# A language-model block on one core: small steps of three norms moved between VectorE, GpSimd and ScalarE

## Chip, cores and metric
The kernel runs on one core of a Trainium2 chip (trn2). The metric is the device time of one execution in microseconds (us); less is better. Engines: PE is TensorE, DVE is VectorE, ACT is ScalarE, POOL is GpSimd, SP is SyncE, which only issues DMAs here.

## What is computed
64 sequences of 128 tokens, model width 256, float32. Cut to what matters, the reference is:

```python
x = take(quantised_table, ids)                     # rows of 256, four tiers of tokens
x = layernorm(x, eps=1e-5)                         # no weight
x = x + mixer(rms(x, norm1_w))                     # first norm in front of it
    # proj = x @ in_proj_w.T -> zgate, u, B, C, dt; conv of 4 taps and silu on u, B, C;
    # scan over 128 steps: z = (z + d*(B u - A y)) / (1 + d*d*A); y = y + d*z; out = y . C
    # (y + D_skip*u) * silu(zgate) @ out_proj_w.T + out_proj_b
h = gelu(rms(x, norm2_w) @ fc1_w.T + fc1_b)        # second norm; 256 -> 1024
h2 = x + h @ fc2_w.T + fc2_b + residual of the block
x3 = layernorm(h2)                                 # third norm
y = dequantised(round(x3 / s) @ weight_int8.T) * weight_scale + bias + h2
    # s from max |x3| over everything, so all of x3 must be known first
```

## The kernel before
The program has three parts. The first reads the table and finds the tiers' maxima; the third quantises and multiplies by the int8 weights, once the maximum of |x3| is known. The change lies in the second, which takes some 1190 of the 1425 us.

The second part works on 16 groups of 4 sequences (G = 4, 512 tokens), in turns. In turn g three groups are under way (`turns`, L1137): group g is in its first stage (norm, projections, start of the scan), p = g - 1 in its second (scan's keys and scores, output projection), m = g - 2 in its third (MLP with FC1, GELU, FC2, and the third norm). Turns 0 and 1, 15, 16 and 17 leave stages out; turns 2 to 14 are one loop. Each engine has its own list of steps in a turn (`pe_turn`, `act_turn`, `dve_turn`, `pool_turn`), carried out strictly in that order; semaphores join the engines. So a step that waits holds up everything behind it on its engine.

The names in the order in which a group meets them:
- `dve_quantise` (L531, L534) and `dve_row_stats` (L541, L544): the rows of group g + 1 and their mean and variance. `pool_norm_factors` (L553 to L568) makes 1/sigma of layer norm and rms in one. `dve_rms_rows` (L578) writes the first norm's rows `xr`; TensorE transposes them (L591), ScalarE copies them to `xT` (L600).
- `pe_small` (L614), `act_small_in`, `dve_conv_small` (L655), `dve_d` (L667), `sp_replicate`: B, C and the step width d, written to DRAM and read back replicated. `act_rep` (L722) makes `X`, the recurrence's factors; `dve_bc` the normalised B and C; `dve_bk` (L733) the scaled B.
- `pool_recurrence` (L747, L749): 64 steps of two operations of 128x32, with the norm factors of the next group and the third norm's factor after 32 of them. It waits for `X` and for the previous group's keys, since these read `Gs`.
- `act_squares` (L756) waits for the last step of the recurrence and stands in ScalarE's list behind GELU 1 of the next turn. `dve_keys` (L770 to L812) follows, then the reciprocal L815 and the queries. TensorE's scores (L928), VectorE's masks (L939), TensorE's outputs (L949), skip (L956) and gate (L963), output projection (L974).
- `pe_u` and `pe_z` (both L604), `act_u_tap0` (L837), `dve_conv_u` (L851), `act_silu_u` (L863): the wide projections and their convolution. z of tile f takes the PSUM bank of u of tile f, so it waits for the convolution of that tile.
- `dve_layer_norm` (L907) and `dve_x2` (L982): the mixer's result added to the normed rows, `xl`. `act_sum_squares` (L992) sums its squares, `dve_rms` (L998 to L1014) takes 1/sqrt by a seed and three Newton steps on 128x4 values, `act_rms_rows` (L1025) scales the rows in the next turn, TensorE transposes them (L1031), ScalarE copies (L1037), then FC1 (L1049), GELU (L1059), FC2 (L1068).
- `pool_residual` (L1078, L1082): first in GpSimd's turn, two additions of 128x1024 for group m. `dve_h2` (L1090), `dve_stats3` and `dve_mean3` (L1099 to L1107), `pool_rstd3` (L1113, L1115), `dve_max3` (L1124 to L1129): third norm's rows, into the reciprocal's buffer `rm`, and the running maximum of their amount.

## Time and profile before

| | |
|---|---|
| median of 3 runs | 1426.91 us (1425.46 to 1430.06) |
| the profiled execution | 1426.78 us; span 1424.9 us |
| granted TensorE clock, mean | 0.95 of full speed |
| TensorE / VectorE / ScalarE / GpSimd busy | 81 / 81 / 53 / 57% |
| second part | some 179 to 1368 us |

The span is from the first to the last instruction. In a row of the timeline the first number is the start and the second the length, both in us; neighbouring rows of one engine may overlap by 0.1 us, since the next operation begins while the last one drains.

### The profile page before, as it was taken

The page shows a single profiled execution, that of the slowest core. Times are in us where ns is not written, and L with a number is a line of the kernel's source. Part 1 is how long each engine was busy: PE and PEld are TensorE (multiplying, and loading weights), DVE is VectorE, ACT ScalarE, POOL GpSimd, SP SyncE. Part 2 cuts the span into 40 slices and gives each one's busy share as a digit, 9 for nine tenths or more (in the row PEclk, how much of TensorE's full clock was granted, in tenths as well). Part 3 has the DMA queues.
Part 4 walks back from the last instruction along what each step waited for, and adds up shares of the span by engine and source line. Part 5 has one row for each costly group of instructions (what it writes and reads, how often), then busy time and mean ns, then how long its engine had stood idle before and what let it go on. Part 6 is the DMA issues. An engine that isn't in the chain of part 4 may idle for free. (4 is left out here: it accounts for less than half of the span.)

```text
span 1424.9 us, 25541 instructions
## 1 busy us (share of the span) xinstructions
PE 1153.5 (81%) x7199; PEld 763.8 (54%) x7206; DVE 1149.6 (81%) x2087; ACT 756.3 (53%) x1108; POOL 814.2 (57%) x2326
## 2 busy tenths in 40 slices
PE   0595034299898989898989899998989898989766
PEld 0353022257575757574747565665657575757444
DVE  4899934688988988888888888888888987788267
ACT  4667343446556464637373737383746455551247
POOL 7870017575858576675757575757575758570100
PEclk9999996599999999999999999999999999999889
DMA  9999500000000000101010100000000000000015
GB/s 364 408 407 424 210 17 17 17 18 18 18 17 23 11 27 6 33 0 33 0 33 4 29 10 23 16 18 17 17 17 17 17 17 18 17 17 1 0 45 192
DMA packets 62069, 92.22 MB, mean 65 GB/s; under 512 B 9102, under 2 KB 55011, under 8 KB 57555
## 3 DMA queue, kind: packets, MB, share of 16 engines
q1 hardware_dynamic: 58386, 82.10, 16.2%
q0 software_dynamic: 3072, 8.39, 1.5%
q10 hardware_dynamic: 576, 1.31, 0.2%
q8 instruction: 16, 0.26, 0.1%
q14 instruction: 19, 0.15, 0.0%
HBM read 81.29 MB, written 10.49 MB: 64 GB/s over the span
## 5 line engine op out<-in xcount | busy, mean ns | idle before, releaser
L747 POOL TENSOR_TENSOR stp<-Gs,X 128x32 f32<-128x32 f32 x1024 | 286.1, 279 | 274.0 <-ACT X L722 174.1
L749 POOL TENSOR_TENSOR Gs<-Gs,stp 128x32 f32<-128x32 f32 x1024 | 287.0, 280 | 80.0
L604 PE MATMUL bank<-xT,w_in 128*128 128x512 f32 x512 | 245.4, 619 | 31.0 <-DVE uT L851 31.0
L1049 PE MATMUL bank<-mT,w_fc 128*128 128x512 f32 x512 | 244.2, 616 | 2.0 <-ACT mT L1037 2.0
L1068 PE MATMUL bank<-w_fc,gl 128*128 128x256 f32 x1024 | 243.0, 381 | 0.0
L1068 PEld LDWEIGHTS bank<-w_fc,gl 128*128 128x128 f32 x1024 | 191.0, 190 | 59.3 <-issue 32.5
L604 PEld LDWEIGHTS bank<-xT,w_in 128*128 128x128 f32 x512 | 95.0, 195 | 142.6 <-issue 89.1
L837 ACT ACTIVATE uT<-bank,cols 128x512 f32<-128x512 f32 x64 | 47.8, 775 | 214.0 <-DVE sz L963 191.4
L1049 PEld LDWEIGHTS bank<-mT,w_fc 128*128 128x128 f32 x512 | 99.5, 200 | 99.7 <-issue 95.0
L851 DVE SCALAR_TENSOR_TENSOR uT<-bank,cols,uT 128x500 f32<-128x500 f32 (+1 forms) x192 | 134.6, 734 | 15.3 <-ACT uT L837 13.0
L339 DVE TENSOR_TENSOR peak<-ring,peak 128x1536 f32<-128x1536 f32 (+2 forms) x67 | 115.3, 1721 | 19.7 <-ACT ring L242 18.1
L1059 ACT ACTIVATE gl<-bank,cols 128x512 f32<-128x512 f32 x128 | 84.8, 685 | 82.3 <-PE bank L1068 73.0
L242 ACT ACTIVATE ring<-ring 128x3072 f32<-128x3072 f32 (+3 forms) x35 | 90.8, 2598 | 51.2 <-DMA ring<-in_table 51.2
L974 PE MATMUL bank<-w_out,sz 128*128 128x256 f32 x512 | 114.2, 382 | 0.0
L974 PEld LDWEIGHTS bank<-w_out,sz 128*128 128x128 f32 x512 | 97.9, 191 | 20.2 <-issue 7.5
L939 DVE TENSOR_TENSOR MT<-bank,causal 128x512 f32<-128x512 f32 x128 | 79.4, 683 | 34.2 <-PE bank L928 34.2
L863 ACT ACTIVATE uT<-uT 128x512 f32<-128x512 f32 x64 | 40.3, 630 | 123.7 <-DVE uT L851 123.3
L815 DVE RECIPROCAL rm<-rm 128x1024 f32<-128x1024 f32 x16 | 104.7, 6545 | 0.0
L280 PE MATMUL bank<-ts,hot 4*128 4x256 f32 x128 | 60.4, 649 | 40.4 <-ACT hot L253 38.9
L226 POOL DMA_INDIRECT h<-in_table,ids x64 | 80.0, 1250 | 19.5 <-issue 19.2
L722 ACT ACTIVATE X<-d_rep,cols 128x512 f32<-128x512 f32 x64 | 73.0, 1195 | 9.0 <-DMA d_rep<-d_rows 9.0
L280 PEld LDWEIGHTS bank<-ts,hot 4*128 4x128 f32 x128 | 39.8, 326 | 57.6 <-ACT hot L253 48.5
(171 smaller groups left out, 1924.8 us busy)
## 6 DMA issues: line engine op xcount, KB each, us to landing
ring<-in_table SPq DMA_DIRECT2D x32, 1536.0 KB, 20.8
d_rep<-d_rows SPq DMA_DIRECT2D x128, 64.0 KB, 2.7
out<-res SPq DMA_DIRECT2D x16, 512.0 KB, 2.9
b_rep<-bc_rows SPq DMA_DIRECT2D x128, 32.0 KB, 1.8
c_rep<-bc_rows SPq DMA_DIRECT2D x128, 32.0 KB, 1.8
w_fc<-in_w_fc SPq DMA_DIRECT2D x2, 1024.0 KB, 8.7
w_in<-in_w_in ACTq DMA_DIRECT2D x1, 1088.0 KB, 5.2
h<-in_table,ids POOLq DMA_INDIRECT x64, 9.8
```

The source lines that it names most:

```text
L242: act.activation(ring[n % RING][0:np_, 0:nr, :], ring[n % RING][0:np_, 0:nr, :], ACT.Abs) \
L280: last = pe.matmul(pair_bank[n % (2 * SETS)][:, r * D:(r + 1) * D], hot4[:, q % 2, (b % 4) * P:(b % 4 + 1) * P], ts4[:], start=True, stop= ...
L339: return dve.tensor_tensor(acc, ring[t][0:np_, r0:r0 + nr, :], acc, ALU.max)
L604: last = pe.matmul(dst, w_in[:, k, c0:c1], xT[:, k, :], start=(k == 0), stop=(k == KD - 1))
L747: pool.tensor_tensor(stp[:], Gs[:, t, ::-1, :], X2[:, t, :, :], ALU.mult).then_inc(rec.sem, 1)
L749: pool.tensor_tensor(Gs[:, t + 1, :, :], Gs[:, t, :, :], stp[:], ALU.add).then_inc(rec.sem, 1)
L815: dve.reciprocal(rm[:], rm[:]).then_inc(inverted.sem, 1)
L851: dve.scalar_tensor_tensor(acc[:, :, i:], ps[:, :, 0:LEN - i], c("u_tap", f * TAPS + TAPS - 1 - i), acc[:, :, i:], ALU.mult, ALU.add).then ...
L974: last = pe.matmul(sbk[n][:, (j % 2) * D:(j % 2 + 1) * D], sz[:, f, j * LEN:(j + 1) * LEN], w_out[:, f, :], start=(f == 0), stop=(f == UT ...
L1049: last = pe.matmul(pj[n % 4][:, :], w_fc1[:, k, n * P:(n + 1) * P], mT[:, k, :], start=(k == 0), stop=(k == KD - 1))
L1059: act.activation(gl[n % LEAD][:], pj[n % 4][:, :], ACT.Gelu_apprx_tanh, bias=c("fc1_bias", n)) \
L1068: last = pe.matmul(sbk[j // 2][:, (j % 2) * D:(j % 2 + 1) * D], gl[n % LEAD][:, j * LEN:(j + 1) * LEN], w_fc2[:, n, :], start=(n == 0 and ...
```

## The change
- The second norm's factor goes from VectorE to GpSimd (`pool_rms`: add eps, power -0.5), after step 46 of the recurrence where the turn has a first and a third stage, behind the whole recurrence otherwise. The division by 256 goes into ScalarE's square (`scale=D ** -0.5`).
- The first norm's rows go from VectorE to ScalarE (`act_norm_rows`), which needs -mean/sigma as a bias: two more multiplications in `pool_norm_factors`. They stand in ScalarE's list behind `act_u_tap0`.
- The third norm's rows go to ScalarE (`act_x3`) one turn later, with a fourth stage and one turn more at the end; `pool_rstd3` makes a bias too (three small operations more) and stands behind the recurrence. `dve_max3` keeps only the maximum.
- `dve_bk` goes to the next turn, in front of `dve_d`; `dve_layer_norm` in front of the masks; at VectorE's end of turn the convolution and x2 come first, then `dve_bc`, the maximum and the third norm's statistics.
- `act_rep` goes two GELUs earlier, `act_small_silu` two later. Turns 2 and 3 are no longer in the loop. Waits are added for buffers whose reader or writer has moved.

```diff
@@ -48,6 +48,7 @@
 CL = LEN // CH
 SC = G * CH
 LANES = HG * SC
+RMS_STEP = 46
...
             pool.wait_ge(ln.sem, ln.at(g, 6))
             pool.tensor_tensor(lnst[:, 6, :], lnst[:, 1, :], lnst[:, 4, :], ALU.mult).then_inc(ln.sem, 1)
+            pool.wait_ge(ln.sem, ln.at(g, 7))
+            pool.tensor_tensor(lnst[:, 7, :], lnst[:, 6, :], minus[:], ALU.mult).then_inc(ln.sem, 1)
+            pool.wait_ge(ln.sem, ln.at(g, 8))
+            pool.tensor_tensor(lnst[:, 7, :], lnst[:, 7, :], mv[:, :, 0], ALU.mult).then_inc(ln.sem, 1)
             pool.tensor_copy(rs1[:, bass.ds(g * G, G)], lnst[:, 1, :]).then_inc(ln.sem, 1)
             pool.tensor_tensor(off1[:, bass.ds(g * G, G)], mv[:, :, 0], lnst[:, 1, :], ALU.mult).then_inc(ln.sem, 1)
 
-        def dve_rms_rows(dve, g):
+        def act_norm_rows(act, g):
 
             if since(g):
-                dve.wait_ge(xr_T.sem, xr_T.at(g - 1))
+                act.wait_ge(xr_T.sem, xr_T.at(g - 1))
             if since(g, 3):
-                dve.wait_ge(xm_T.sem, xm_T.at(g - 3))
-            dve.wait_ge(ln.sem, ln.at(g))
+                act.wait_ge(xm_T.sem, xm_T.at(g - 3))
+            act.wait_ge(ln.sem, ln.at(g))
             for j in range(G):
-                dve.tensor_scalar(xr[:, j, :], rows(g, j), mv[:, j, 0:1], lnst[:, 6, j:j + 1],
-                                  ALU.subtract, ALU.mult).then_inc(xr_ready.sem, 1)
+                act.activation(xr[:, j, :], rows(g, j), ACT.Identity, bias=lnst[:, 7, j:j + 1],
+                               scale=lnst[:, 6, j:j + 1]).then_inc(xr_ready.sem, 1)
...
@@ -618,6 +625,8 @@
 
         def act_small_in(act, g):
             bc_in, dt_raw = tb[0][:, 0:LEN], tb[1][:, 0:LEN]
+            if since(g):
+                act.wait_ge(bc_ready.sem, bc_ready.at(g - 1))
             act.wait_ge(small_mm.sem, small_mm.at(g))
...
@@ -772,6 +781,7 @@
 
                 dve.wait_ge(s_mm.sem, s_mm.at(g - 1))
 
+            dve.wait_ge(bk_ready.sem, bk_ready.at(g))
             dve.tensor_tensor(Kf[:, :, 0:CL], first(bk[:]), first(Gs[:, 0:CL, 1, :]), ALU.mult).then_inc(k_ready.sem, 1)
             dve.tensor_tensor(Kf[:, :, 2 * CL:3 * CL], second(bk[:]), second(Gs[:, 0:CL, 1, :]), ALU.mult) \
...
-                act.activation(gl[n][:, (j % 2) * D:(j % 2 + 1) * D], xl[:, j, :], ACT.Square,
+                act.activation(gl[n][:, (j % 2) * D:(j % 2 + 1) * D], xl[:, j, :], ACT.Square, scale=D ** -0.5,
                                accum_out=ssq[:, 0, j:j + 1]).then_inc(ssq_ready.sem, 1)
 
-        def dve_rms(dve, g):
-
-            dve.wait_ge(ssq_ready.sem, ssq_ready.at(g))
...
-            for _ in range(3):
-                dve.wait_ge(rsq.sem, rsq.at(g, n))
-                dve.scalar_tensor_tensor(ssq[:, 3, :], ssq[:, 2, :], -0.5, ssq[:, 2, :], ALU.mult, ALU.mult) \
-                    .then_inc(rsq.sem, 1)
-                dve.wait_ge(rsq.sem, rsq.at(g, n + 1))
-                dve.tensor_tensor(ssq[:, 4, :], ssq[:, 3, :], ssq[:, 1, :], ALU.mult).then_inc(rsq.sem, 1)
-                dve.wait_ge(rsq.sem, rsq.at(g, n + 2))
-                dve.scalar_tensor_tensor(ssq[:, 2, :], ssq[:, 4, :], 1.5, ssq[:, 2, :], ALU.add, ALU.mult) \
-                    .then_inc(rsq.sem, 1)
-                n += 3
+        def pool_rms(pool, g):
+
+            pool.wait_ge(ssq_ready.sem, ssq_ready.at(g))
+            pool.tensor_tensor(ssq[:, 1, :], ssq[:, 0, :], eps6[:], ALU.add).then_inc(rsq.sem, 1)
+            pool.wait_ge(rsq.sem, rsq.at(g, 1))
+            pool.tensor_tensor(ssq[:, 2, :], ssq[:, 1, :], half[:], ALU.pow).then_inc(rsq.sem, 1)
...
@@ -1109,20 +1103,30 @@
         def pool_rstd3(pool, g):
             pool.wait_ge(bn3.sem, bn3.at(g))
             if since(g):
-                pool.wait_ge(ln3.sem, ln3.at(g - 1))
+                pool.wait_ge(x3.sem, x3.at(g - 1))
             pool.tensor_tensor(lnst[:, 5, :], mv3[:, :, 1], eps5[:], ALU.add).then_inc(ln3.sem, 1)
             pool.wait_ge(ln3.sem, ln3.at(g, 1))
-            pool.tensor_tensor(rs3[:, bass.ds(g * G, G)], lnst[:, 5, :], half[:, 0:G], ALU.pow).then_inc(ln3.sem, 1)
-
-        def dve_max3(dve, g, staged):
-
-            dve.wait_ge(q_ready.sem, q_ready.at(staged))
-            dve.wait_ge(ln3.sem, ln3.at(g))
-            dve.wait_ge(mu3_ready.sem, mu3_ready.at(g))
-            tmp3 = rm[:].rearrange("p t l -> p (t l)").rearrange("p (j c) -> p j c", j=G)
+            pool.tensor_tensor(lnst[:, 5, :], lnst[:, 5, :], half[:, 0:G], ALU.pow).then_inc(ln3.sem, 1)
+            pool.wait_ge(ln3.sem, ln3.at(g, 2))
+            pool.tensor_tensor(back3[:], lnst[:, 5, :], minus[:], ALU.mult).then_inc(ln3.sem, 1)
+            pool.tensor_copy(rs3[:, bass.ds(g * G, G)], lnst[:, 5, :])
+            pool.wait_ge(ln3.sem, ln3.at(g, 3))
+            pool.tensor_tensor(back3[:], back3[:], mv3[:, :, 0], ALU.mult).then_inc(ln3.sem, 1)
+
+        tmp3 = rm[:].rearrange("p t l -> p (t l)").rearrange("p (j c) -> p j c", j=G)
+
+        def act_x3(act, g, staged):
+
+            act.wait_ge(q_ready.sem, q_ready.at(staged))
+            if since(g):
+                act.wait_ge(mx.sem, mx.at(g - 1, 1))
+            act.wait_ge(ln3.sem, ln3.at(g))
             for j in range(G):
-                dve.tensor_scalar(tmp3[:, j, :], rows(g, j), mu3[:, bass.ds(g * G + j, 1)],
-                                  rs3[:, bass.ds(g * G + j, 1)], ALU.subtract, ALU.mult).then_inc(x3.sem, 1)
+                act.activation(tmp3[:, j, :], rows(g, j), ACT.Identity, bias=back3[:, j:j + 1],
+                               scale=rs3[:, bass.ds(g * G + j, 1)]).then_inc(x3.sem, 1)
+
+        def dve_max3(dve, g):
+
...
 
         def turns(eng, turn):
-            turn(0, True, False, False, True)
-            turn(1, True, True, False, True)
-            with eng.Fori(2, GROUPS - 1) as g:
-                turn(g, True, True, True, True)
-            turn(GROUPS - 1, True, True, True, False)
-            turn(GROUPS, False, True, True, False)
-            turn(GROUPS + 1, False, False, True, False)
+            turn(0, True, False, False, False, True)
+            turn(1, True, True, False, False, True)
+            turn(2, True, True, True, False, True)
+            turn(3, True, True, True, True, True)
+            with eng.Fori(4, GROUPS - 1) as g:
+                turn(g, True, True, True, True, True)
+            turn(GROUPS - 1, True, True, True, True, False)
+            turn(GROUPS, False, True, True, True, False)
+            turn(GROUPS + 1, False, False, True, True, False)
+            turn(GROUPS + 2, False, False, False, True, False)
...
                         act_squares(act, p)
                     if first and n == 2:
+                        act_rep(act, g, (0,))
+                    if first and n == 3:
+                        act_rep(act, g, (1,))
+                    if first and n == 4:
                         act_small_silu(act, g)
-                    if first and n == 4:
-                        act_rep(act, g, (0,))
-                    if first and n == 5:
-                        act_rep(act, g, (1,))
                     if first and n == 6:
                         act_small_norm(act, g)
                 if second:
                     act_utok(act, p)
                 if first:
                     act_small_rsqrt(act, g)
+                if fourth:
+                    act_x3(act, g - 3, p if second else GROUPS - 1)
                 if first:
                     act_u_tap0(act, g)
+                if nxt:
+                    act_norm_rows(act, g + 1)
                 if first:
                     act_silu_u(act, g, (0, 1))
+                    act_silu_u(act, g, (2,))
                 if second:
                     act_sum_squares(act, p, 0)
                 if first:
-                    act_silu_u(act, g, (2,))
+                    act_silu_u(act, g, (3,))
                 if second:
                     act_sum_squares(act, p, 1)
-                if first:
-                    act_silu_u(act, g, (3,))
+            act_norm_rows(act, 0)
...
                 if first:
                     dve_conv_small(dve, g)
+                if second:
+                    for hg in range(HG):
+                        dve_bk(dve, p, hg)
                 if first:
...
@@ -1248,6 +1262,7 @@
                 if nxt:
                     dve_row_stats(dve, g + 1)
                 if second:
+                    dve_layer_norm(dve, p)
                     for hh in range(4):
...
@@ -1259,39 +1274,29 @@
                     dve_gate(dve, p, (0, 1))
                     dve_skip(dve, p, (2, 3))
                     dve_gate(dve, p, (2, 3))
+                if first:
+                    dve_conv_u(dve, g, (0, 1))
+                    dve_conv_u(dve, g, (2,))
+                if second:
+                    dve_x2(dve, p, 0)
+                if first:
+                    dve_conv_u(dve, g, (3,))
+                if second:
+                    dve_x2(dve, p, 1)
+                if first:
+                    dve_bc(dve, g)
+                if fourth:
+                    dve_max3(dve, g - 3)
                 if third:
                     for j in range(G):
                         dve_stats3(dve, m, j)
                     dve_mean3(dve, m)
-                if second:
-                    dve_layer_norm(dve, p)
-                if first:
-                    dve_conv_u(dve, g, (0, 1))
-                    dve_bc(dve, g)
-                if nxt:
-                    dve_rms_rows(dve, g + 1)
-                if second:
-                    dve_x2(dve, p, 0)
-                if first:
-                    dve_conv_u(dve, g, (2,))
-                if second:
-                    dve_x2(dve, p, 1)
-                if first:
-                    dve_conv_u(dve, g, (3,))
-                if second:
-                    dve_rms(dve, p)
-                if first:
-                    for hg in range(HG):
-                        dve_bk(dve, g, hg)
-                if third:
-                    dve_max3(dve, m, p if second else GROUPS - 1)
             dve_quantise(dve, 0)
             dve_row_stats(dve, 0)
-            dve_rms_rows(dve, 0)
             turns(dve, turn)
...
@@ -1299,17 +1304,23 @@
                     pool_recurrence(pool, g, range(0, CL // 2))
                 if nxt:
                     pool_norm_factors(pool, g + 1)
+                if first and third:
+                    pool_recurrence(pool, g, range(CL // 2, RMS_STEP))
+                    pool_rms(pool, p)
+                    pool_recurrence(pool, g, range(RMS_STEP, CL))
+                elif first:
+                    pool_recurrence(pool, g, range(CL // 2, CL))
+                if second and not (first and third):
+                    pool_rms(pool, p)
                 if third:
                     pool_rstd3(pool, m)
-                if first:
-                    pool_recurrence(pool, g, range(CL // 2, CL))
             pool_norm_factors(pool, 0)
             turns(pool, turn)
```

On GpSimd, at the end of a turn in the loop, the list before ends with the recurrence's steps (L747, L749), then the loop's branch, and the residual of the next turn (L1078, L1082):

```order
L747 TENSOR_TENSOR stp<-Gs,X 128x32
L748 REGISTER_ALU
L749 TENSOR_TENSOR Gs<-Gs,stp 128x32
L1137 REGISTER_ALU
L1137 COMPARE_AND_BRANCH
L1078 TENSOR_TENSOR h<-h,xl 128x1024
L1082 TENSOR_TENSOR h<-h,fc_b 128x1024
```

Now the third norm's factor stands between them; L1109 is its power, behind the last step and an addition (L1107), and L1072, L1076 are the residual's additions:

```order
L1109 TENSOR_TENSOR lnst<-lnst,half 128x4
L1110 REGISTER_ALU
L1111 TENSOR_TENSOR back<-lnst,minus 128x4
L1112 ISA
L1112 COPY rs<-lnst 128x4
L1113 REGISTER_ALU
L1114 TENSOR_TENSOR back<-back,mv 128x4
L1143 REGISTER_ALU
L1143 COMPARE_AND_BRANCH
L1072 TENSOR_TENSOR h<-h,xl 128x1024
L1076 TENSOR_TENSOR h<-h,fc_b 128x1024
```

Five operations on 128x4 have moved in between the last step and the residual.

On GpSimd at the end of turn 1, before: the last steps (L747, L749), then the loop begins with the residual.

```order
L749 TENSOR_TENSOR Gs<-Gs,stp 128x32
L747 TENSOR_TENSOR stp<-Gs,X 128x32
L749 TENSOR_TENSOR Gs<-Gs,stp 128x32
L1137 UNCONDITIONAL_BRANCH
L1137 ISA
L1078 ISA
L1078 TENSOR_TENSOR h<-h,xl 128x1024
```

After, with L1008 and L1010 the second norm's factor of group 0:

```order
L756 TENSOR_TENSOR stp<-Gs,X 128x32
L758 TENSOR_TENSOR Gs<-Gs,stp 128x32
L1008 TENSOR_TENSOR ssq<-ssq,eps 128x4
L1010 TENSOR_TENSOR ssq<-ssq,half 128x4
L1072 TENSOR_TENSOR h<-h,xl 128x1024
L1076 TENSOR_TENSOR h<-h,fc_b 128x1024
```

The factor that VectorE made beside the recurrence comes after its last step there.

On VectorE, the end of a turn in the loop. Before, behind the Newton steps: bk (L733), the third norm's rows (L1124) and their maximum:

```order
L733 SCALAR_TENSOR_TENSOR bk<-X,cols,b_rep 128x64x8 x2
L1124 REGISTER_ALU
L1124 TENSOR_SCALAR rm<-h,mu,rs 128x256
L1124 ISA
L1124 TENSOR_SCALAR rm<-h,mu,rs 128x256
L1124 ISA
L1124 TENSOR_SCALAR rm<-h,mu,rs 128x256
L1124 ISA
L1124 TENSOR_SCALAR rm<-h,mu,rs 128x256
L1127 TENSOR_REDUCE mx<-rm 128x4
L1129 TENSOR_TENSOR gmax<-gmax,mx 128x4
```

After: the last of B and C (L690), the maximum alone (L1131, L1133), the third norm's statistics:

```order
L690 TENSOR_TENSOR bcd<-bc,nrm 128x128
L1130 ISA
L1131 TENSOR_REDUCE mx<-rm 128x4
L1132 ISA
L1133 TENSOR_TENSOR gmax<-gmax,mx 128x4
L1093 BN_STATS st<-h 128x6
L1093 ISA
L1093 BN_STATS st<-h 128x6 x2
L1093 ISA
L1093 BN_STATS st<-h 128x6
L1099 BN_AGGR mv<-st 128x2 x4
```

The Newton steps, bk and the rows are gone from the end of the turn; the statistics have come there.

## Rows read from the trace of the kernel before

**Rows 1.** The page, busy us, share of the span and instructions of each engine.
```profile
PE 1153.5 (81%) x7199; PEld 763.8 (54%) x7206; DVE 1149.6 (81%) x2087; ACT 756.3 (53%) x1108; POOL 814.2 (57%) x2326
```
**Rows 2.** Timeline of TensorE around a turn's start: start us, us, engine, line, operation, [idle before].
```profile
852.65 1.98 PE L604 MATMUL bank<-xT,w_in 128*128 128x512 f32 x4 [0.76 <-DVE uT L851]
855.63 1.98 PE L604 MATMUL bank<-xT,w_in 128*128 128x512 f32 x4 [1.00 <-DVE uT L851]
860.08 1.09 PE L1031 MATMUL bank<-ident,xr 128*128 128x128 f32 x8 [2.46 <-ACT xr L1025]
861.52 1.94 PE L614 MATMUL bank<-xT,w_in 128*32 128x128 f32 x32 [0.35 <-ACT xT L600]
863.39 7.71 PE L1049 MATMUL bank<-mT,w_fc 128*128 128x512 f32 x16
```
**Rows 3.** Timeline of ScalarE's squares and VectorE's keys in the same turn.
```profile
814.00 6.53 DVE L815 RECIPROCAL rm<-rm 128x1024 f32<-128x1024 f32 x1
...
870.21 1.91 ACT L756 ACTIVATE utok<-Gs 128x2048 f32<-128x2048 f32 x1
...
872.15 1.23 DVE L770 TENSOR_TENSOR rm<-utok 128x1024 f32<-128x1024 f32 x1 [3.48 <-ACT utok L756]
...
882.26 6.55 DVE L815 RECIPROCAL rm<-rm 128x1024 f32<-128x1024 f32 x1
```
**Rows 4.** Timeline of GpSimd in the same turn.
```profile
839.35 0.20 POOL L557 TENSOR_TENSOR lnst<-lnst 128x4 f32<-128x4 f32 x1
839.63 0.20 POOL L560 TENSOR_TENSOR lnst<-lnst,mv 128x4 f32<-128x4 f32 x1
...
841.70 0.38 POOL L1113 TENSOR_TENSOR lnst<-mv,eps 128x4 f32<-128x4 f32 x1
842.26 1.03 POOL L1115 TENSOR_TENSOR rs<-lnst,half 128x4 f32 x1 [0.17 <-POOL lnst L1113]
843.26 0.24 POOL L747 TENSOR_TENSOR stp<-Gs,X 128x32 f32<-128x32 f32 x1
...
866.09 2.43 POOL L1078 TENSOR_TENSOR h<-h,xl 128x1024 f32 x1 [0.29 <-issue]
868.69 2.35 POOL L1082 TENSOR_TENSOR h<-h,fc_b 128x1024 f32 x1 [0.17 <-issue]
882.70 0.25 POOL L747 TENSOR_TENSOR stp<-Gs,X 128x32 f32<-128x32 f32 x1 [11.66 <-ACT X L722]
```
**Rows 5.** Timeline of VectorE, the end of that turn.
```profile
841.54 1.67 DVE L907 SCALAR_TENSOR_TENSOR xl<-h,rs,out_b 128x256 f32<-128x256 f32 x4 [0.27 <-POOL lnst L566]
843.14 3.98 DVE L851 SCALAR_TENSOR_TENSOR uT<-bank,cols,uT 128x508 f32<-128x508 f32 x6
```
**Rows 6.** Timeline, the first turns, and L815's starts further on.
```profile
270.51 0.25 POOL L747 TENSOR_TENSOR stp<-Gs,X 128x32 f32<-128x32 f32 x1 [12.08 <-DVE Kf L812]
...
313.39 1.71 ACT L1025 ACTIVATE xr<-xl,ssq 128x256 f32<-128x256 f32 x4 [1.08 <-DVE ssq L1014]
...
320.82 2.35 POOL L1078 TENSOR_TENSOR h<-h,xl 128x1024 f32 x1
...
324.58 1.91 ACT L756 ACTIVATE utok<-Gs 128x2048 f32<-128x2048 f32 x1
...
336.71 6.55 DVE L815 RECIPROCAL rm<-rm 128x1024 f32<-128x1024 f32 x1
...
1223.38 6.55 DVE L815 RECIPROCAL rm<-rm 128x1024 f32<-128x1024 f32 x1
```
**Rows 7.** Timeline of turn 16: squares, residual's second addition, key, reciprocal.
```profile
1274.79 1.91 ACT L756 ACTIVATE utok<-Gs 128x2048 f32<-128x2048 f32 x1 [0.79 <-POOL Gs L749]
...
1277.23 3.13 POOL L1082 TENSOR_TENSOR h<-h,fc_b 128x1024 f32<-128x1024 f32 x1 [0.16 <-issue]
...
1278.08 3.23 DVE L775 TENSOR_TENSOR Kf<-bk,Gs 128x512 f32<-128x512 f32 x1
...
1289.06 6.55 DVE L815 RECIPROCAL rm<-rm 128x1024 f32<-128x1024 f32 x1
```
**Rows 8.** Timeline of ScalarE in the last turn with an MLP.
```profile
1325.57 1.70 ACT L1025 ACTIVATE xr<-xl,ssq 128x256 f32<-128x256 f32 x4 [6.20 <-DVE ssq L1014]
```

27 lines of the change are left out of this document (11 added, 16 removed).

## The prediction, made before the changed kernel had run

> **What bounds the kernel now.** I read the busy shares first: TensorE and VectorE are each busy 81% of the span, GpSimd 57% [rows 1], so no engine is the bound by itself and the order of the steps within a turn has to be followed. The scan takes 16 turns; in the middle they repeat to 0.01 us, so one turn is read: from one L815 to the next it is 68.26 us [rows 3]. I count inside a turn from K, the end of the keys (814.1 us; L815 starts then, and 68.26 us later again).
>
> TensorE waits only between two turns: 0.76 and 1.00 us for VectorE's convolution, 2.46 us for the normalised rows of the second norm, 0.35 us for a copy, together 4.57 us, and starts FC1 at 863.39 = K + 49.3 [rows 2]. ScalarE's squares follow FC1's start by 6.82 us (870.21 = K + 56.1), 1.94 us later VectorE begins the keys (L770) and needs 10.2 us for them: K' = K + 68.26 [rows 3]. GpSimd's recurrence starts at 882.70, so K + 0.35 in each turn, and ends 0.29 us before the residual, at 865.80 = K + 51.7 [rows 4]. The squares need that end, yet start 4.4 us later. So there are two loops through the keys: one by TensorE and FC1 (68.26 us, the bound) and one by GpSimd's recurrence (51.7 + 1.94 + 10.2 = 63.9 us, with 4.4 us of slack).
>
> **The TensorE loop gets shorter.** VectorE loses, in each turn, the four rows of the first norm, the same of the third, and the twelve small operations of the second norm; the layer-norm rows (1.67 us, L907) and bk go to where it waited [rows 5]. After the gates come the convolution and x2 back to back, so the waits of 0.76 and 1.00 us go. The second norm's sums of squares: the convolution starts at K + 29.0 (843.14) less the layer-norm rows 1.67 and the third norm's statistics 2.2, both moved, so at K + 25.1; twelve of its operations at 3.98 for six, with gaps 8.6, four of x2 1.7, ScalarE's last two squares 1.1: about K + 36.5 [rows 5]. GpSimd comes to step 46 at about K + 37.6 (46 steps of 0.66, the norm factors, and what VectorE holds up), so it should not wait there; add and power give the factor at K + 39. Four activations take 1.71 us (L1025 [rows 6]) and end at K + 40.7, while TensorE gets to these transposes at 860.08 less the three waits of 4.22, K + 41.8. So the 2.46 goes too, with 1.1 us to spare. The 0.35 goes since the copy now lies beside the transposes. FC1 starts at K + 49.3 - 4.57 = K + 44.7, and the squares could start at K + 51.5. The eight activations that ScalarE gains (3.4 us at L1025's rate) lie in its waits for VectorE. X moved to two steps earlier waits for its DMA and delays the small convolution's square by some 9 us; TensorE may wait up to 1 us there, and that lies ahead of a longer wait (below): nothing.
>
> **The GpSimd loop gets no shorter.** Start K + 0.14 instead of 0.35, since X is there first: -0.21. The third norm's factor leaves the recurrence: -1.56 (841.70 to 843.26). Two multiplications more in the norm factors: 2 x 0.28 (839.35 to 839.63) = +0.56. Second norm's factor: 0.28 + 1.00 (L1115's start to the next) less 0.1 of overlap = +1.2 [rows 4]. The layer-norm rows now lie beside recurrence steps; four at 0.42 us against steps of 0.33: +0.35. Sum +0.34, so the recurrence ends at K + 52.0, which is now later than ScalarE's K + 51.5: this loop binds.
>
> **Where the residual now falls.** This decides the sign. Before, residual (2.43 and 2.35 us) ended at 871.04, 1.1 us before the keys [rows 3, 4]. Now the third norm's factor stands behind the recurrence: 0.28 + 1.03 + 0.28 + 0.14 + 0.28 = 2.1 us, then 0.3 us of issue: the residual starts 2.4 us after the recurrence ends and ends beyond 7.3. The squares start 0.04 us after that end, and L770 at 2.0. So both residual additions meet the keys. What a meeting costs is seen in turn 16, where no new group starts: the second addition ran from 1277.23 and took 3.13 us instead of 2.35; VectorE's L775 took 3.23 us instead of 1.1, and from squares to L815 it is 1289.06 - 1274.79 = 14.27 us against 12.05 in a quiet turn [rows 3, 7]. So one meeting costs the keys 2.2 us. With two: L770 runs to 3.2, the first addition to 5.4, L775 to 6.4, the second addition to 8.6, L776 to 9.5, where it was 5.24: d = 4.3 us (bounds: 3.7, if GpSimd wins the first, and 4.7, two whole additions).
>
> The Trainium skill (SBUF — State Buffer, section SBUF: two separate sides) says that GpSimd and a VectorE operation with two SBUF inputs take a shared port pair as an exclusive lock, for a whole instruction, first come first served. The 3.23 us row agrees. Taken strictly it charges two whole additions, 2 x 2.35 = 4.7 us, which would make the time 5 us longer than the sum below; the row has 2.2, which I use.
> Period: 52.0 + 0.04 + 1.94 + 10.2 + 4.3 = **68.5 us**, against 68.26. TensorE then waits some 4 us before the scores and outputs instead of between turns: it is idle as long as before.
>
> **Start, end and sum**, by K of each group. First recurrence: first norm's rows are later by 0.56 + 0.3, the recurrence by 0.56: K(0) = 270.4 + 1.5 = 271.9 [rows 6]. In turn 1 there is no third part, and the second norm's factor stands behind the *whole* recurrence. That ended at 320.82; now 1.5 + 0.56 later, and 1.4 earlier since bk is no longer beside it: 321.4. Factor at 322.7, where it was 313.2 (L1025 waits until 313.39). The squares followed that factor by 11.4 (324.58) [rows 6]; now the squares are at 334.1: +9.5 us, once, and no cover, since all of ScalarE's turn is queued behind these rows. The residual is done by then, so no meeting. K(1) to K(14) are 13 intervals: 68.8 + 12 x 68.5 = 890.8 against 886.7 (336.71 to 1223.38 [rows 6]): +4.1. The next (no norm factors, but two meetings): 63.9 against 65.7 (to 1289.06), -1.8. Last turns: the second norm's factor is not held up by the residual and comes 4.8 us earlier than 1325.5 (L1025 waited 6.20 us [rows 8]); against that, max of group 14 on the path 1.4, factor +0.7, rows and one turn more +0.6: -2.1, and TensorE may clock better after a shorter pause: -0.4. Sum 9.5 + 4.1 - 1.8 - 2.5 = +9.3 us. The profiled execution took 1426.78 (span 1424.9), the median of three runs is 1426.91: **1436 us**.
>
> **Rivals.**
> - *The additions and the keys don't hold each other.* For: the recurrence's short steps beside most VectorE work show nothing. Against: the 3.23 us row. Period 64.2, 13 turns give -51.8, the last -6.1, so 9.5 - 51.8 - 6.1 - 3 = -51: 1375 us.
> - *Only one of the two meets* (the third norm's factor is slower, or the order falls so that one addition goes through beside ScalarE's squares): d = 2.2, period 66.4, 9.5 - 23.2 - 3.9 - 2.5 = -20: 1407 us.
> - *It meets as foretold, and the recurrence stays as it was:* d = 3.7 or the recurrence 0.5 shorter; period 67.9 to 68.1, 1428 us, no measurable change.
> - *Slower still:* GpSimd gets to step 46 before the sums of squares. The slack is 1.2 us; if ScalarE's first-norm rows cost twice L1025's 0.43 us and wait for the norm factors besides, 1 us of each turn is lost inside the loop: 69.5, 1449 us. It decides as soon as the squares come after K + 37.6.
>
> **How the numbers follow.** Forecast 0.50 (1430 to 1443: 0.5 us per turn either way), no change 0.15, one meeting 0.14, none 0.10, slower still 0.11. Under about 0.3% (1422.6 to 1431.2) a measurement of this kernel can't tell a change: faster 0.24, same 0.16, slower 0.60. The range that leaves out the no-meeting case and most of the last is 1402 to 1446.
>
> **What the new profile would show.** Residual rows (128x1024) starting 2 to 3 us after the last recurrence step, one of them over 3 us; L775's and L776's successors at over 3 us in most turns; squares released by GpSimd instead of standing behind GELU; TensorE's waits at the scores, none before the transposes of the second norm; one gap of about 10 us in TensorE in turn 2; L815's successors 68.5 us apart. I am wrong if the keys stay at 10.2 us with the residual beside them, if the residual lies elsewhere, or if GpSimd waits at step 46.

## The result and the profile after

The changed kernel took 1455.3 us in the median of four runs (1438.0, 1452.9, 1457.7 and 1472.1), the kernel before 1426.9 us (1425.5 to 1430.1, four runs); without the run of 1472.1, which the comparison leaves out (as it does one of 1474.8 in e9 and one of 1463.1 in e1, each over 1.5% above the fastest run of its kernel), the ratio is 1.015, 95% interval 1.010 to 1.020. It is slower, as foretold, but by 28 us and not by 9, and 1455.3 lies above the range (1402 to 1446). It is also far less steady: 34 us between its own runs, where the kernel before has 5. Four more runs of the same kernel (e9, below) took 1437.0, 1437.1, 1440.7 and 1474.8, so the median of all eight is 1446.8: how much slower it is depends on the execution. The profiled execution took 1457.7 us (span 1455.9).

The page after, answering [rows 1]: busy time and instructions of each engine; the clock that TensorE was granted, in tenths, over 40 slices of the span; the queue q14, which fetches instructions, with packets, MB and share.

```profile
PE 1174.9 (81%) x7199; PEld 783.5 (54%) x7206; DVE 1109.5 (76%) x1768; ACT 819.9 (56%) x1236; POOL 863.4 (59%) x2438
...
PEclk9999997589999999999999989898989898998989
...
q14 instruction: 74, 0.61, 0.2%
```

VectorE has lost 40 us of work and ScalarE gained 64, as the diff says. TensorE has the same 7199 instructions, but is 21 us longer busy with them [rows 1]. The clock row shows why: from slice 24 on, it is below full speed in almost every second slice. In the page of the kernel before, the same row is full there:

```profile
PEclk9999996599999999999999999999999999999889
```

Each group's reciprocal of the keys, L815 before [rows 3, 6], is L825 here. Its starts give the turns; K(0) to K(15) are these starts, and K is the one that a turn begins with. Timeline of VectorE, L825 alone:

```profile
271.94 6.53 DVE L825 RECIPROCAL rm<-rm 128x1024 f32<-128x1024 f32 x1
...
347.27 6.54 DVE L825 RECIPROCAL rm<-rm 128x1024 f32<-128x1024 f32 x1
...
758.53 6.54 DVE L825 RECIPROCAL rm<-rm 128x1024 f32<-128x1024 f32 x1
...
827.20 6.54 DVE L825 RECIPROCAL rm<-rm 128x1024 f32<-128x1024 f32 x1
...
898.96 6.54 DVE L825 RECIPROCAL rm<-rm 128x1024 f32<-128x1024 f32 x1
...
1257.21 6.53 DVE L825 RECIPROCAL rm<-rm 128x1024 f32<-128x1024 f32 x1
...
1321.71 6.54 DVE L825 RECIPROCAL rm<-rm 128x1024 f32<-128x1024 f32 x1
```

| stretch | before | after | difference | forecast |
|---|---|---|---|---|
| to K(1) | 336.7 | 347.3 | +10.6 | +9.5 |
| K(1) to K(8), 7 turns | 477.3 | 479.9 | +2.6 | +2.2 |
| K(8) to K(14), 6 turns | 409.4 | 430.0 | +20.6 | +1.9 |
| K(14) to K(15) | 65.7 | 64.5 | -1.2 | -1.8 |
| K(15) to the end of the span | 135.8 | 134.2 | -1.6 | -2.5 |
| span | 1424.9 | 1455.9 | +31.0 | +9.3 |

(The forecast's +4.1 for 13 intervals is divided by 7 and 6.) So four of the five stretches are right within 1.1 us, and one is wrong by 19: from K(8) on the six turns take 71.6 to 71.8 us each, where up to there they took 68.6 on average. Both kinds of turn are in one execution, doing the same work. TensorE in a turn of the first kind (K = 758.53; 766.17 is K + 7.6), start, us, and in brackets the wait before:

```profile
766.17 3.14 PE L938 MATMUL bank<-Qf,Kf 32*128 32x64 f32 x64 [2.27 <-DVE Qf L832]
769.24 3.78 PE L1062 MATMUL bank<-w_fc,gl 128*128 128x256 f32 x8
772.95 2.30 PE L959 MATMUL bank<-MT,utok 128*64 128x128 f32 x32
775.18 2.01 PE L938 MATMUL bank<-Qf,Kf 32*128 32x64 f32 x64
777.12 3.70 PE L611 MATMUL bank<-xT,w_in 128*128 128x512 f32 x8
```

and of the second kind (K = 898.96):

```profile
906.61 2.01 PE L938 MATMUL bank<-Qf,Kf 32*128 32x64 f32 x64 [0.23 <-DVE Qf L832]
908.56 1.99 PE L1062 MATMUL bank<-w_fc,gl 128*128 128x256 f32 x8
912.47 3.17 PE L959 MATMUL bank<-MT,utok 128*64 128x128 f32 x32 [1.92 <-DVE MT L949]
915.57 3.69 PE L938 MATMUL bank<-Qf,Kf 32*128 32x64 f32 x64
919.19 6.00 PE L611 MATMUL bank<-xT,w_in 128*128 128x512 f32 x8
```

Stretches of 5 us in both: length, TensorE's busy time (operations), its granted clock, DMA share, GB/s:

```profile
765.00:770.00 5.00, 3.83 (x66) 0.68 0.00 0
770.00:775.00 5.00, 5.00 (x40) 0.63 0.00 0
...
913.00:918.00 5.00, 4.90 (x76) 0.56 0.00 0
918.00:923.00 5.00, 5.00 (x29) 0.50 0.00 0
```

In both turns TensorE works for a while at the lower of the clock's two levels (1.2 GHz instead of 2.4), some 7 us in the first and 10 us in the second, right behind a wait: 64 scores take 3.14 or 3.69 us instead of 2.01, eight matmuls of the projection 6.00 instead of 3.70. In the first kind it lies on the first scores and FC2 (L1062), and TensorE would have waited 1.9 us for the masks behind these anyway, so 1.0 us remains of it. In the second kind it lies behind the wait for the masks, on work that everything waits for: the first scores and FC2 run at full speed, and the rest loses 3.17 - 2.30, 3.69 - 2.01 and 6.00 - 3.70, together some 4.9 us. What follows from it, at GpSimd's step 46 and at the squares:

```profile
811.27 1.92 ACT L765 ACTIVATE utok<-Gs 128x2048 f32<-128x2048 f32 x1 [0.87 <-POOL Gs L758]
...
939.88 0.20 POOL L1008 TENSOR_TENSOR ssq<-ssq,eps 128x4 f32<-128x4 f32 x1 [2.58 <-ACT gl L1002]
...
954.66 1.91 ACT L765 ACTIVATE utok<-Gs 128x2048 f32<-128x2048 f32 x1
```

At 811.27 (K + 52.7) the squares are released by GpSimd, as foretold. At 954.66 (K + 55.7) they follow a recurrence that ends only at K + 55.65, since GpSimd has waited 2.58 us at step 46 for the sums of squares; these come late because TensorE is late. The turn is now set by TensorE's work up to the sums and by the recurrence's last 18 steps behind them. From there 1.9 us to the keys and 14 us of keys give the 71.6.

The keys themselves, on VectorE at the end of a turn of the first kind (they answer to [rows 3]):

```profile
744.37 1.22 DVE L779 TENSOR_TENSOR rm<-utok 128x1024 f32<-128x1024 f32 x1 [5.07 <-ACT utok L765]
745.51 1.10 DVE L785 TENSOR_TENSOR Kf<-bk,Gs 128x512 f32<-128x512 f32 x1
746.51 1.11 DVE L786 TENSOR_TENSOR Kf<-bk,Gs 128x512 f32<-128x512 f32 x1
...
747.77 2.28 DVE L793 SCALAR_TENSOR_TENSOR ends<-Gs,rm_end 128x8 f32<-128x8 f32 x1
...
750.05 4.07 DVE L802 TENSOR_TENSOR Qf<-Gs,c_rep 128x512 f32<-128x512 f32 x2
```

and GpSimd's residual in the next turn (it answers to [rows 4]):

```profile
812.86 0.20 POOL L1114 TENSOR_TENSOR back<-back,mv 128x4 f32<-128x4 f32 x1
816.30 2.38 POOL L1072 TENSOR_TENSOR h<-h,xl 128x1024 f32 x1 [3.24 <-issue]
818.85 3.10 POOL L1076 TENSOR_TENSOR h<-h,fc_b 128x1024 f32 x1 [0.17 <-issue]
```

The keys take 14.0 to 14.2 us (758.53 less 744.37), 3.9 to 4.1 more than before. The two meetings are there, with an operation on 128x8 that needs 2.28 us instead of 0.17, and a pair that needs 4.07 instead of 2.03. But they are later ones than I named: between the third norm's factor (L1114) and the residual GpSimd stands still for 3.24 us for nothing that the profile shows. Before it was 0.29 us there [rows 4]. This is where its program returns to the loop's start; it happens at each of the ten returns (3.23 to 3.45 us), and never in the turns that are written out. The queue q14, which fetches instructions, moved 74 packets; before it was 19.

### The profile page after: what moved, and what is told of

Its sections match the earlier page's. It is cut to its first block and busy times, and to the rows that moved or that the text cites. A ratio compares the mean times of both kernels' runs of the same rounds, so it can differ in the third digit from the quotient of the medians.

```text
span 1455.9 us, 24842 instructions
## 1 busy us (share of the span) xinstructions
PE 1174.9 (81%) x7199; PEld 783.5 (54%) x7206; DVE 1109.5 (76%) x1768; ACT 819.9 (56%) x1236; POOL 863.4 (59%) x2438
## 5 line engine op out<-in xcount | busy, mean ns | idle before, releaser
L758 POOL TENSOR_TENSOR Gs<-Gs,stp 128x32 f32<-128x32 f32 x1024 | 293.1, 286 | 80.8
L1062 PE MATMUL bank<-w_fc,gl 128*128 128x256 f32 x1024 | 254.4, 394 | 0.0
L611 PE MATMUL bank<-xT,w_in 128*128 128x512 f32 x512 | 249.9, 634 | 0.2 <-DVE uT L861 0.2
L1043 PE MATMUL bank<-mT,w_fc 128*128 128x512 f32 x512 | 237.0, 601 | 7.4 <-ACT mT L1031 7.4
L1062 PEld LDWEIGHTS bank<-w_fc,gl 128*128 128x128 f32 x1024 | 198.0, 197 | 62.0 <-issue 37.5
L611 PEld LDWEIGHTS bank<-xT,w_in 128*128 128x128 f32 x512 | 100.3, 204 | 109.3 <-issue 102.7
L1043 PEld LDWEIGHTS bank<-mT,w_fc 128*128 128x128 f32 x512 | 95.9, 192 | 100.1 <-issue 94.1
L825 DVE RECIPROCAL rm<-rm 128x1024 f32<-128x1024 f32 x16 | 104.6, 6540 | 0.0
L938 PE MATMUL bank<-Qf,Kf 32*128 32x64 f32 x2048 | 79.4, 314 | 27.6 <-DVE Qf L832 27.6
L938 PEld LDWEIGHTS bank<-Qf,Kf 32*128 32x128 f32 x2048 | 74.6, 225 | 37.6 <-DVE Qf L832 19.8
```

The lines of the kernel that those rows point to most:

```text
L611: last = pe.matmul(dst, w_in[:, k, c0:c1], xT[:, k, :], start=(k == 0), stop=(k == KD - 1))
L758: pool.tensor_tensor(Gs[:, t + 1, :, :], Gs[:, t, :, :], stp[:], ALU.add).then_inc(rec.sem, 1)
L825: dve.reciprocal(rm[:], rm[:]).then_inc(inverted.sem, 1)
L938: last = pe.matmul(score_bank[hh][:, t:t + CL], Kf[own, hg * G + j, ch * CL:ch * CL + P], Qf[own, hg, t:t + CL], start=True, stop=True)
L1043: last = pe.matmul(pj[n % 4][:, :], w_fc1[:, k, n * P:(n + 1) * P], mT[:, k, :], start=(k == 0), stop=(k == KD - 1))
L1062: last = pe.matmul(sbk[j // 2][:, (j % 2) * D:(j % 2 + 1) * D], gl[n % LEAD][:, j * LEN:(j + 1) * LEN], w_fc2[:, n, :], start=(n == 0 and ...
```

## Experiments

Each is the changed kernel with the edit shown, unless it says otherwise. "Turn" is the mean from K(1) to K(14), 13 turns, "E" the end of the recurrence in a steady turn, counted from K; "slow" is how many of these 13 turns have the first projection at half clock (6 us or more instead of 3.7) in the profiled execution, and "half" how many us of them the trace's record of the granted clock has at 1.2 GHz, wherever that falls. Intervals are those of the ratio to the kernel before, run on the same chip.

| kernel | turn | E | keys | slow | half | median us (range), ratio and interval |
|---|---|---|---|---|---|---|
| before | 68.2 | 51.8 | 10.1 | 0 | 44 | 1426.9 (1425 to 1430) |
| changed | 70.0 | 52.7; 55.7 | 14.0 | 6 | 89 | 1455.3 (1438 to 1472); 1.015 (1.010 to 1.020) |
| e9_changed_again | 68.4 | 52.4 | 14.0 | 0 | 41 | 1438.9 (1437 to 1475); 1.007 (1.005 to 1.010) |
| e2_shifted_code | 68.2 | 51.8 | 14.4 | 0 | 31 | 1436.6 (1436 to 1437); 1.008 (1.006 to 1.009) |
| e1_early_factor | 68.6 | 52.4 | 14.0 | 1 | 51 | 1431.2 (1430 to 1463); 1.004 (1.002 to 1.005) |
| e10_rows_of_d_later | 68.7 | 52.7 | 14.1 | 0 | 79 | 1443.8 (1442 to 1444); 1.011 (1.009 to 1.014) |
| e11_before_unrolled | 68.2 | 53.1 | 10.1 | 0 | 44 | 1426.3 (1424 to 1430); 1.000 (0.999 to 1.001) |
| e4_residual_first | 66.5 | 51.8 | 12.4 | 1 | 10 | 1412.8 (1410 to 1414); 0.990 (0.989 to 0.992) |
| e5_residual_vector | 66.6 | 53.6 | 10.1 | 3 | 31 | 1411.3 (1407 to 1413); 0.988 (0.985 to 0.990) |
| e12_no_residual | 64.4 | 52.4 | 10.1 | 0 | 0 | 1380.1 (1380 to 1381); 0.967 (0.965 to 0.969) |
| e3_masks_first | 69.0 | 52.9 | 14.0 | 0 | 44 | 1449.7 (1447 to 1451); 1.016 (1.015 to 1.018) |
| e8_scores_twice | 69.6 | 52.4; 55.1 | 14.1 | 0 | 55 | 1461.8 (1455 to 1463); 1.022 (1.019 to 1.025) |
| e13_both_waits_filled | 68.8 | 52.4 | 14.0 | 0 | 3 | 1449.7 (1446 to 1452); 1.017 (1.014 to 1.020) |
| e17_both_filled_in_loop | 68.4 | 52.4 | 14.0 | 0 | 3 | 1439.3 (1436 to 1441); 1.008 (1.006 to 1.010) |
| e7_first_and_early | 66.9 | 51.8 | 12.4 | 2 | 20 | 1406.9 (1401 to 1414); 0.985 (0.981 to 0.990) |
| e6_vector_and_early | 66.9 | 53.6 | 10.1 | 4 | 41 | 1401.8 (1397 to 1409); 0.981 (0.977 to 0.986) |
| e14_vector_early_filled | 66.0 | 53.9 | 10.1 | 0 | 0 | 1402.9 (1403 to 1407); 0.985 (0.982 to 0.988) |
| e15_first_early_filled | 67.0 | 52.4 | 12.4 | 0 | 14 | 1416.8 (1414 to 1419); 0.993 (0.991 to 0.995) |
| e16_filled_in_loop | 65.7 | 53.6 | 10.1 | 0 | 0 | 1391.5 (1389 to 1399); 0.977 (0.974 to 0.980) |

My theory after the two traces: the recurrence's loop and the residual in the keys are what I forecast and cost what I forecast; the rest is TensorE's clock, which falls behind its waits, and hurts in the turns in which the slow stretch lies behind the wait for the masks. Rivals: the gap at the loop's return, ten times 3 us; the turns written out; X moved earlier; or a start loss that isn't one.

**The start: e1.** In turn 1 too, the factor stands at step 46.

```
-                if first and third:
+                if first and second:
                     pool_recurrence(pool, g, range(CL // 2, RMS_STEP))
...
-                if second and not (first and third):
+                if second and not first:
                     pool_rms(pool, p)
```

> The changed kernel with one edit: in turn 1 too, the second norm's factor stands at step 46 of the recurrence and not behind its end. Theory (start loss is once, 9 us, and everything else follows in step): the interval from the first to the second reciprocal of the keys (L825 at 271.9 and 347.3) falls from 75.3 to about 66.5 us, and the whole kernel gets 8 to 10 us shorter than the changed kernel in a run in which TensorE's clock falls in the same way. Rival (the start loss is taken up again by a later wait, since the turns settle on their own spacing anyway): below 3 us.

Measured: K(0) to K(1) is 66.5 us, where it was 75.3; in the changed kernel this row starts at 347.27.

```profile
338.34 6.53 DVE L825 RECIPROCAL rm<-rm 128x1024 f32<-128x1024 f32 x1
```

The start loss is 8.9 us and comes back in full. The profiled run has one slow turn (K(13) to K(14): 71.6 us). Taking 3 us off for it leaves 1428 us, against the 1437 of a changed kernel without a slow turn (e9). One of its five runs took 1463.1, so the spread of the changed kernel is still there.

**The gap at the loop's return: e2.** Waits that are met at once, ahead of GpSimd's turns; they shift the loop by 50 instructions.

```
                 pool.wait_ge(w_late, 16 * len(LATE_WEIGHTS))
+                for _ in range(100):
+                    pool.wait_ge(begun, 1)
                 pool_turn(pool)
```

> The changed kernel with waits that are met at once added to GpSimd's program ahead of the scan; they only shift where its loop lies in the instruction stream. In the changed kernel GpSimd stands still for 3.2 to 3.4 us at each return to the loop's start, just ahead of the residual, and fetches instructions there; before it was 0.3 us. Theory (the gap depends on where the loop lies, and costs nothing since GpSimd has time there): the gap falls to 0.3 us, the residual starts 2.4 us after the recurrence and meets the first three products of the keys instead of the later ones; the keys take 14.0 to 14.5 us as before (they take 14.1 now), and the time changes by less than 5 us. Rival (the gap lies in the loop that sets the turn, ten times 3 us): the time falls by 25 to 30 us.

GpSimd's residual in the turn that ends at K(8), VectorE's keys beside it, and the queue in the page:

```profile
809.96 3.24 POOL L1072 TENSOR_TENSOR h<-h,xl 128x1024 f32 x1 [0.36 <-issue]
813.37 3.05 POOL L1076 TENSOR_TENSOR h<-h,fc_b 128x1024 f32 x1 [0.17 <-issue]
```
```profile
809.77 1.23 DVE L779 TENSOR_TENSOR rm<-utok 128x1024 f32<-128x1024 f32 x1 [5.06 <-ACT utok L765]
810.91 3.26 DVE L785 TENSOR_TENSOR Kf<-bk,Gs 128x512 f32<-128x512 f32 x1
814.10 3.31 DVE L786 TENSOR_TENSOR Kf<-bk,Gs 128x512 f32<-128x512 f32 x1
```
```profile
q14 instruction: 24, 0.20, 0.0%
```

The gap is gone (0.36 us), and 50 of q14's 74 packets with it, so it is a fetch of instructions, and it depends on where the loop lies. In the trace's list of GpSimd's instructions the loop has 302, from the 679th on (from the 729th in e2); before it had 289, from the 368th on. The packets, five fewer at each return, and the shift agree with that; where the blocks begin, and so whether 302 instructions from the 679th on must leave them, no run here shows. Now this is the picture that I had forecast, row by row: residual 2.2 us behind the recurrence, L785 and L786 over 3 us each, keys of 14.4 us, turns of 67.8 to 68.7. The time is 1436.6, the forecast was 1436. The rival (30 us for the gap) is out; with the later meeting keys were 0.3 us shorter, not longer.

The time is also steady here, within 0.4 us in four runs, and there is no slow turn, although TensorE waits as before. I can't show that the shift is the reason for that.

**The kernel before, with turns 2 and 3 written out: e11.**

```
             turn(1, True, True, False, True)
-            with eng.Fori(2, GROUPS - 1) as g:
+            turn(2, True, True, True, True)
+            turn(3, True, True, True, True)
+            with eng.Fori(4, GROUPS - 1) as g:
                 turn(g, True, True, True, True)
```

> The kernel before with turns 2 and 3 written out ahead of the loop, as the change has them; the work and its order are the same. Theory (whether GpSimd stands still for 3.3 us at the return to its loop's start depends on where the loop lies in its instructions, and writing out two turns moves it): either nothing changes (0.3 us gap, 1425 to 1429 us, q14 with some 25 packets), or the gap appears, the residual moves from 1.1 us ahead of the keys to 2 us into them, the keys take 12 us instead of 10.1, and the time is 1440 to 1450 us. A time between, or a gap without a slower kernel, speaks against it.

The time does not change: 1426.3 against 1426.1 us, a gap of 0.30 us, 25 packets in q14. The recurrence ends 1.3 us later (K + 53.1), within the 4.4 us of slack that it had. The form of the loop costs nothing by itself, and where the loop landed here there is no fetch.

**X moved earlier: e10.** act_rep and the small SiLU back to their old places.

```
                     if first and n == 2:
-                        act_rep(act, g, (0,))
-                    if first and n == 3:
-                        act_rep(act, g, (1,))
-                    if first and n == 4:
                         act_small_silu(act, g)
+                    if first and n == 4:
+                        act_rep(act, g, (0,))
+                    if first and n == 5:
+                        act_rep(act, g, (1,))
```

> The changed kernel with ScalarE's rows of X (act_rep) and the small convolution's SiLU back where they stood in the kernel before (behind the fourth and fifth GELU, and behind the second). Theory (the wait of TensorE for the small convolution's squares, 0.6 to 1.7 us a turn, lies ahead of a longer wait, but adds to the idle time in which the clock falls): that wait goes to below 0.3 us, GpSimd's recurrence starts some 0.2 us later, and the time is 1436 to 1445, with no or few turns above 71 us. Rival (the wait hides entirely and has no part in the clock): the number of slow turns is as in the changed kernel and the times spread over 1438 to 1458 as there.

TensorE's wait for the small convolution's squares is gone from the steady turns. GpSimd starts the recurrence 0.27 us behind L825, as in the changed kernel (0.26), where I expected 0.2 more. The time, 1442 to 1444 us, lies above the changed kernel's best runs (1437): TensorE now waits up to 3.7 us ahead of the scores instead, and in the four turns from K(4) on these run at half clock throughout (3.69 us). The wait that the move added is hidden, as booked; it has a part in where the idle time lies (79 us at half clock against 41 in e9), and that can't be priced by itself.

**What the residual costs and where: e4, e5, e12.** In e4 the additions stand right behind the recurrence, in e5 on VectorE ahead of the keys, in e12 they are left out but for one column.

```
             # e4 and e5, start of GpSimd's turn
-                if third:
-                    pool_residual(pool, m)
             # e4, end of GpSimd's turn
+                if second:
+                    pool_residual(pool, p)
                 if third:
                     pool_rstd3(pool, m)
             # e5, VectorE's turn
                     dve_d(dve, g)
+                if third:
+                    pool_residual(dve, m)
                 if second:
                     dve_keys(dve, p)
```

> The changed kernel with one edit: GpSimd's residual additions come right behind the recurrence, ahead of the third norm's factor and of the return to the loop's start, so they start 0.1 to 0.3 us after the recurrence instead of 5.4. Theory (what the residual costs is how much of it lies beside the keys): the first addition has passed 1.9 us of its 2.4 before the first product of the keys starts, one and a half additions meet the keys, and these take 12.2 to 12.8 us instead of 14.1; turns of 66.5 to 67.2 us and a time of 1410 to 1420 us if TensorE stays at full clock, up to 1435 if the half clock falls on the projection. Rival (each addition that meets the keys at all costs the same, however late): 14 us and no gain.

GpSimd's additions, and VectorE's second and third product of the keys beside them:

```profile
729.48 2.37 POOL L1072 TENSOR_TENSOR h<-h,xl 128x1024 f32 x1
732.01 3.12 POOL L1076 TENSOR_TENSOR h<-h,fc_b 128x1024 f32 x1 [0.17 <-issue]
```
```profile
732.85 3.27 DVE L785 TENSOR_TENSOR Kf<-bk,Gs 128x512 f32<-128x512 f32 x1
736.04 1.14 DVE L786 TENSOR_TENSOR Kf<-bk,Gs 128x512 f32<-128x512 f32 x1
```

Only L785 is held (3.27 us), and the keys take 12.4 us, 2.3 more than undisturbed: one meeting, as in [rows 7] (2.2). 1412.8 us, as expected, and faster than the kernel before by 1%, with one slow turn (69.8 us).

> The changed kernel with one edit: both residual additions go from GpSimd to VectorE, where it waits for ScalarE's squares ahead of the keys. Theory (the only thing that joins GpSimd's and VectorE's work at the turn's end is the residual beside the keys): the keys take 10.1 us as in the kernel before, the recurrence's end (K + 51.8) still binds, so turns are 51.8 + 1.9 + 10.2 = 64.0 us apart against 66.2 with the residual first and 68.2 to 71.7 in the changed kernel, and the time is 1378 to 1388 us with TensorE at full clock on its path; each turn in which the projection runs at half clock costs 3.5 us more, up to 1425. Rival (the keys are slowed by something else at this place, the recurrence's end or the fetch at the loop's return): keys of 12 us or more and a time above 1405.

VectorE's additions, and two of GpSimd's steps beside them:

```profile
727.41 1.26 DVE L1072 TENSOR_TENSOR h<-h,xl 128x1024 f32 x1
728.76 1.23 DVE L1076 TENSOR_TENSOR h<-h,fc_b 128x1024 f32 x1
```
```profile
727.67 1.11 POOL L758 TENSOR_TENSOR Gs<-Gs,stp 128x32 f32<-128x32 f32 x1
728.86 1.24 POOL L756 TENSOR_TENSOR stp<-Gs,X 128x32 f32<-128x32 f32 x1
```

1411.3 us instead of 1378 to 1388. The keys are back to 10.1 us, but two steps of the recurrence that meet the additions take 1.1 and 1.2 us instead of 0.25, and it ends at K + 53.6, 1.8 us later than in e4. The hold goes both ways: I had priced one direction alone, and the turns are 65.65 us and not 64.0. The other miss is the clock: three turns of 69.6 us, each with a slow projection.

> The changed kernel with the residual additions left out but for one column each (4 instead of 128x1024 elements a row), so that the waits stay and the work goes; the sum of the scan's output and the bias is left out of the result by that. It prices the residual wherever it stands: with it on VectorE the keys took 10.1 us but the recurrence ended at K + 53.6 instead of K + 51.8. Theory (that 1.8 us is the price of the two additions on VectorE beside the recurrence's steps): end at K + 51.8, keys of 10.1 us, turns of 63.9 us, unless TensorE's slow clock falls on the projection, where they are 67.5 to 68; 1380 to 1400 us. Rival (the recurrence ends later for another reason, such as the fetch at the loop's return): end at K + 53.6 and turns of 65.6.

1380.1 us, keys of 10.05, turns of 64.5, and not a microsecond at half clock between K(1) and K(14), with no wait filled; TensorE is idle for 2.3 us in such a turn, where in e9 it is 4.5. The recurrence ended at K + 51.8 to 51.9 in the first turns and at 52.4 in the loop, so of e5's 53.6 the two additions explain 1.2 to 1.8 us. The whole residual on GpSimd costs 56 us against a changed kernel without slow turns. The rival of the prediction "no holding, 1375" was the right price (1380) for a condition that does not hold.

**Whether TensorE's waits are the cause: e3, e8, e13, e17.** In e3 the layer-norm rows go back behind the gates, so that the masks are 1.7 us earlier. In e8 the first scores are computed twice, in e13 the transposes of u too; e17 does both in the loop's turns alone. The doubled work gives the same values.

```
             # e3, VectorE's turn
                 if second:
-                    dve_layer_norm(dve, p)
                     for hh in range(4):
                         dve_mask(dve, p, 0, hh)
...
                     dve_gate(dve, p, (2, 3))
+                    dve_layer_norm(dve, p)
             # e8, e13: pe_scores
-            for j in range(G):
+            for j in (tuple(range(G)) + tuple(range(G)) if hg == 0 else range(G)):
             # e13: pe_u_T; in e17 both only where g is the loop's register
-            for f in range(UT):
+            for f in (*range(UT), *range(UT)):
```

> The changed kernel with one edit: VectorE's four layer-norm rows (1.67 us) go back behind the gates, so that the masks come 1.7 us earlier. In the changed kernel TensorE waits 1.9 us for the masks from turn 9 on, runs at half clock right behind that wait, and the projection (L611) takes 6.0 us instead of 3.7; these turns are 71.6 us apart, the earlier ones 68.6. Theory (the wait for the masks puts the slow clock on TensorE's path): the wait falls to about 0.3 us, the first projection takes 3.7 us in all turns, all turns are 68.5 to 68.7 us apart, and the time is 1434 to 1440 us in every run. Rival (TensorE's idle time per turn alone brings the slow clock, wherever it stands): turns of over 71 us stay, and the time is 1450 or more in some runs.

Half right. The first projection takes 3.7 us in every steady turn, and no turn reaches 71 us. But the time is 1449.7: the turns are 69.0 us apart with E at K + 52.9, and K(14) to K(15) takes 69.3 us instead of 64.5. TensorE still waits 1.4 to 3.1 us ahead of the scores, and now up to 1.7 us ahead of the second norm's transposes as well, since GpSimd comes to step 46 at K + 38.3 instead of 37.9. Why its steps are slower there I did not separate.

> The changed kernel, in which TensorE computes the scores of the first four heads twice (64 matmuls, 2.0 us, the same result), so that it works where it waited 1.9 us for the masks. Theory (the wait for the masks, with the waits before it, is what lets the clock fall just ahead of the projection): more work, yet no turn of 71.6 us; turns of 68.1 to 68.9 us, the first projection at 3.7 us in all of them, 1434 to 1440 us in every run. Rival (the clock falls whether TensorE works there or not, or the wait just moves behind the added matmuls): turns of over 71 us stay, and with them times of 1445 to 1460 in some runs.

Wrong on the time. TensorE in one of its longer turns (K = 972.83):

```profile
980.49 7.00 PE L938 MATMUL bank<-Qf,Kf 32*128 32x64 f32 x128 [2.72 <-DVE Qf L832]
987.42 3.69 PE L1062 MATMUL bank<-w_fc,gl 128*128 128x256 f32 x8
```

No projection is slow any more, but behind the wait of 2.72 us for the queries the 128 scores take 7.0 us (3.8 at full clock), and FC2 behind them 3.69 instead of 1.99. From K(4) on every second turn is one of these, most of them 71.2 us long. One wait filled, the other still brings the half clock, and it falls on what now has no cover. These two experiments did not tell cause from neighbour.

> The changed kernel with TensorE's two long waits both filled with work that changes nothing: the transposes of u are computed twice (16 more, 2.1 us, ahead of the wait for the keys) and the scores of the first heads twice (64 more, 2.0 us, ahead of the wait for the masks). With the scores alone doubled the slow clock fell on them, behind the wait for the keys, and turns of 71.2 us stayed. Theory (TensorE's clock falls behind its waits, and only because it waits): with 4.1 us more work a turn no score, projection or FC2 matmul runs at half clock in the steady turns, all turns are 67.8 to 68.6 us apart, and the time is 1430 to 1440 us in every run. Rival (the clock falls at this place whatever TensorE does, or the added work is simply in the way): half-clock stretches in most turns, and 1455 or more.

TensorE in the turn from K(5) on:

```profile
632.85 3.80 PE L938 MATMUL bank<-Qf,Kf 32*128 32x64 f32 x128 [0.52 <-DVE Qf L832]
...
642.86 3.70 PE L611 MATMUL bank<-xT,w_in 128*128 128x512 f32 x8
```

With 4.1 us more work in each turn, all steady turns are 68.4 to 68.8 us long, and the mean clock of the execution is 0.970, where the changed kernel had 0.937 and 0.950 (e9) in its two profiled ones. The time does not follow (1449.7), since the added work also stands in the first and last turns, where there was no wait to fill: K(1) to K(2) takes 72.1 us instead of 68.5, and K(14) to K(15) 68.7 instead of 64.5.

> The changed kernel with both waits filled (transposes of u and first scores computed twice) in the steady turns alone. With both filled everywhere no steady turn had a stretch at half clock and all were 68.4 to 68.8 us apart, but the turns at either end took 12 us more. Theory: start and end as in the changed kernel, steady turns as with both filled, together 1436 to 1442 us in every run, where the changed kernel itself has 1437 to 1475. Rival (the time in between is taken back anyway): 1446 or more.

1439.3 us, 1436 to 1441: this is the changed kernel with its TensorE kept busy, and it has none of the slow turns. The clock from K(1) to K(14) in e9 (the changed kernel unedited) and in e17:

```profile
347.38:1236.48 889.10, 831.51 (x5451) 0.98 0.07 18
```
```profile
347.32:1236.21 888.89, 853.05 (x6331) 1.00 0.07 18
```

The turns are equally long (68.4), but in e9 eleven of the 13 have a stretch at half clock, 41 us in all, and in e17 one has, 3 us; in e13 it is 3 us too. This shows that the waits bring the half clock. It does not show as firmly that filling them takes away the slow turns: four of the changed kernel's eight runs took 1453 us or more, none of e17's four did, but none of e2's and e10's four did either, with the waits unfilled. And against the steady runs of the changed kernel (1437 to 1441) e17 gains nothing.

The Trainium skill (TensorE: Matmul & The Clock Gate, section HAM oscillation — how this bites in real kernels) describes a kernel in which the wait for a DMA ahead of each tile makes TensorE start that tile throttled, again and again. The traces here agree in kind; but the waits are for VectorE, they are shorter than that kernel's (1.9 to 2.7 us), and only a part of each turn of 68 us follows them at half clock.

**The changed kernel once more: e9.** No edit.

> The changed kernel once more, with nothing changed: its runs so far lie between 1438 and 1458 us, and in the profiled one (1457.7) six turns of 71.6 us follow eight of 68.6. Theory (each execution has the same turns, and differs only in how many of them have the projection at half clock): the profiled run is 1437 us plus 3.1 us for each turn of over 71 us, within 3 us, whatever it comes to. Rival (something else differs from run to run): the count of slow turns does not give the time.

No turn above 71 us, and 1440.7 us, 3.7 above the 1437 expected: a miss, by a case that I had not counted. From K(14) to K(15) it took 67.6 us instead of 64.5, since there the first scores were slow (3.04 us) and GpSimd waited 3.58 us at step 46. So the number of slow turns gives the time only if the slow stretch of turn 15 is counted as well, again at 3.1 us. Two more runs took 1437.0 and 1437.1, and the fourth 1474.8 with a mean clock of 0.927; it has no trace, and at 3.1 us a turn it would be some twelve slow turns (an estimate). The forecast of 1436 is what the changed kernel takes when no turn is slow.

**Together: e6, e7, e14 to e16.** Factor early and residual moved (e6: VectorE, e7: first on GpSimd); then with the first heads' scores computed twice (e14, e15), and twice in the loop's turns alone (e16).

> Both edits together: residual additions on VectorE, and turn 1's second-norm factor at step 46. Theory (the start loss is separate from the turns' spacing): 8 to 10 us less than with the residual on VectorE alone, 1370 to 1380 us. Rival (with shorter turns the start is covered by something else, or TensorE's slow clock takes it back): less than 4 us of difference.

> Both edits together: residual right behind the recurrence on GpSimd, and turn 1's second-norm factor at step 46. With the residual first alone it was 1412.8 us. Theory: the interval from the first to the second reciprocal falls from 74.5 to 66.5 us, and the time is 1402 to 1406. Rival: above 1409.

e6 is 9.5 us below e5, as was expected in size, but at 1401.8 it lies above the 1370 to 1380 expected, with four slow turns of 69.5 us. e7 is 5.9 us below e4, and at 1406.9 between its theory and its rival; it has two slow turns (70 us) where e4 has one.

> The kernel with the residual on VectorE and turn 1's factor early (1401.8 us, four of its turns 69.5 us long with the projection at half clock, the others 65.7), and the scores of the first heads computed twice. There TensorE waits only for the masks (1.9 us) and 0.7 us for the small convolution. Theory (the wait for the masks is what those four turns come from): 2 us more work a turn, no turn above 67 us, and the time falls by 10 to 16 us to 1386 to 1392. Rival (filling the wait only moves the slow stretch): turns of 68 us and more stay, and the time is 1400 or more.

> The kernel with the residual right behind the recurrence on GpSimd and turn 1's factor early (1406.9 us, two of its turns 70 us long, the others 66.2 to 66.8), and the scores of the first heads computed twice. Theory: no turn above 67.5 us and 1397 to 1401 us. Rival: turns of 69 us and more stay, and the time is 1405 or more.

In e14 the four slow turns are gone, all 12 turns from K(2) on are 65.9 to 66.2 us, and yet the total is 1402.9: against e6 the doubled scores cost 2.2 us between K(0) and K(1), 1.7 between K(14) and K(15), and 3.6 behind K(15). In e15 they gain nothing in the loop either (67.0 us against 66.9), where the recurrence ends at K + 52.4 instead of 51.8 and two turns of 68 us have slow scores, and it is 10 us slower than e7, which the ends make up: 5.5 us between K(0) and K(1), 1.5 between K(14) and K(15), 4.0 behind. Both missed, e15 by far.

> The residual on VectorE, turn 1's factor early, and the scores of the first heads computed twice in the steady turns alone (4 to 14), not in the first and last ones, where TensorE had no wait to fill and the doubled scores cost 2 to 4 us each. Theory (filled in the steady turns the added work is free and keeps the clock up; elsewhere it is plain cost): 66.0 us for each steady turn, no turn of 69 us among them, and 1393 to 1398 us with little spread, against 1402.9 with the scores doubled everywhere and 1401.8 (1397 to 1409) without. Rival (the slow stretch comes back in the first or last turns, or the gain there was chance): 1400 or more, or a spread of 10 us.

K(1) and K(14) of e16:

```profile
337.53 6.54 DVE L825 RECIPROCAL rm<-rm 128x1024 f32<-128x1024 f32 x1
...
1191.28 6.54 DVE L825 RECIPROCAL rm<-rm 128x1024 f32<-128x1024 f32 x1
```

13 turns of 65.67 us, and 1391.5 us, 2.3% below the kernel before (0.974 to 0.980) and 1.5 us below the best that was expected. It computes 64 matmuls twice in each of the loop's 11 turns, and its median is 10 us below that of e6 without them. Between K(1) and K(14) it has nothing at half clock where e6 has 41 us and four slow turns. The size of the gain is less sure than its sign: e6's four runs lie between 1397 and 1409, e16's five between 1389 and 1399, and the intervals of the two ratios overlap. Two of the five took 1396 and 1399; these have no trace.

## Why the prediction was right and where it failed

- *GpSimd's loop binds.* Right up to K(8). TensorE started FC1 at K + 44.4 to 45.3 (forecast 44.7), the sums of squares were ready at K + 35.9 to 36.8 (36.5), GpSimd came to step 46 at K + 37.0 to 38.1 (37.6) without a wait, and ended at K + 51.8 (e2) to 52.7 (52.0).
- *The residual meets the keys twice, d = 4.3.* Right: 3.9 to 4.1 us, 4.3 in e2 (14.4 less 10.1), and e4 confirms 2.2 to 2.3 for one meeting. By the rule of the Trainium skill (SBUF — State Buffer, section SBUF: two separate sides) taken strictly it was 4.7. In e2 L785 and L786 are 2.15 and 2.2 us longer than alone, and the additions themselves 0.8, so each of the two is held for most of an addition.
- *The residual starts 2.4 us behind the recurrence.* Wrong in the loop: 5.1 to 5.3, by the fetch of 3.3 us. This was one of my own signs of being wrong ("if the residual lies elsewhere"). It changed which of the keys' operations are held, and hardly how long; that the sum came out all the same is luck. Without the fetch it is 2.2 (e2). The five terms that I added to 2.1 give 2.0.
- *Period 68.5.* Right for 7 of 13 turns (68.6 on average) and for all 13 in e2 (68.2) and e9 (68.4).
- *Start +9.5.* Right: 10.6, of which e1 gives 8.9 back. *Turns at the end -1.8 and -2.5:* -1.2 and -1.6.
- *No wait at step 46, and TensorE's waits only at the scores.* This is the step that failed. I wrote that TensorE "then waits some 4 us before the scores and outputs instead of between turns: it is idle as long as before", and booked nothing for it; "GpSimd waits at step 46" was another of my signs of being wrong, and in six turns it does. TensorE's idle time is about as long as before (3.9 to 6.1 us a turn from K(3) on, before 4.6), but lies elsewhere. Before, the waits (4.57 us [rows 2]) fell close together just ahead of FC1, and the half clock behind them cost 0.9 us in L614 (1.94 us [rows 2]; the same group in the changed kernel, L621, takes 1.08) and 0.6 in FC1 (7.71 us [rows 2], now 7.13). Now the waits lie ahead of the scores (2.2 to 2.7 us in the turns of the first kind) or ahead of the masks' product (1.9 in those of the second), and the half clock that follows can fall on scores and projection, 3.1 us of each turn when it does. Six such turns are 19 of the 22 us that the sum is short. The term mis-sized is K(1) to K(14): +4.1 forecast, +23.3 measured.
- *Rival "slower still", 1449, "decides as soon as the squares come after K + 37.6".* It was the right place and sign: in the slow turns they came at K + 40.9 and GpSimd waited 2.58 us. The cause that I gave, slow rows on ScalarE, was not it (four rows took 2.08 us, and no one waited for them).
- *X earlier books nothing.* The wait is as forecast: TensorE waited 0.6 to 1.6 us there. Without the move (e10) the median is 5 us above e9's, so nothing speaks for a cost; whether the move gains, by where it puts the idle time, was not separated.

How the slow stretch gets from covered to uncovered work can be read in part. In the profiled run the first scores took 2.01, 2.36, 2.59 and 3.14 us in four turns in a row, and then the stretch jumped to the projection and stayed. e1 shows the same creep over seven turns. In e9 the trace's record of the clock shows what creeps: from K(5) to K(12) the half-clock stretches begin 68.3 us apart while the turns take 68.4, so each begins 0.1 us earlier in its turn (from K + 9.8 to K + 9.1), and the first scores, which at full clock end at K + 9.7, take from K(8) on 2.06, 2.16, 2.25, 2.36 and 2.47 us. In the changed kernel's first profiled run the turns from K(4) on took 68.5 to 68.9, and it went faster: K + 9.6, 9.2, 8.9, 8.3, then K + 14.7 behind the masks. In the kernel before, turns and stretches were both 68.3 us apart, and from K(5) on the stretch stayed at K + 47.1 to 47.2. So a turn longer by 0.1 to 0.6 us than the stretches' spacing moves them. Open stays what keeps the stretches 68.3 us apart, why e2 has a stretch in only five of its 13 turns, and why one execution has no slow turn and the next six.

## What to carry to other kernels

Look at where an engine with a variable clock will be idle after a change, not only for how long: the same idle time ahead of covered work is free, ahead of uncovered work it is paid a second time. Price a long GpSimd operation beside VectorE by both directions, and put it where it meets neither engine's path; here moving two additions was worth 25 us. Take more than one trace of such a kernel: here the first had six slow turns and the second none. If a kernel's runs spread more than those of the one before, list the intervals between equal instructions in one trace: two spacings side by side show the cause faster than a comparison of totals.

## What the runs showed of the hardware

- Computing 64 matmuls twice in each of eleven turns lowered a kernel's median by 10 us (e6 to e16, 1401.8 to 1391.5, with overlapping ranges), since the wait that they fill had brought TensorE's lower clock: 41 us of it in 13 turns became none.
- GpSimd's return to its loop's start cost 3.1 to 3.5 us or 0.3 to 0.4 us, depending on 50 instructions ahead of the loop (e2), with 74 or 24 packets in the instruction queue. Here GpSimd had slack for it; what it costs elsewhere no run shows.
- VectorE's operation on 128x8 took 2.28 us instead of 0.17 beside one of GpSimd's long additions: an operation is held however small it is.
